# A new static order of stages on every engine of a two-layer graph network kernel

### What does this kernel compute?

```python
# layer 0, H = 8 heads of 32
e = einsum('whqd,whkd->whqk', q, k)
e = where(e >= 0, e, 0.2 * e)
attn = softmax(where(adj > 0, e, NEG))
h = layernorm(attn @ v, g1, b1)
x = layernorm(concat([h, features]) @ Wffn.T, g2, b2) + features
# layer 1
attn = softmax(q @ k.T / sqrt(32))
for r in range(4):
    out = out + (attn * (adj == r)) @ v_r
x = ln(x + out @ Wo + bo, g1, beta1)
x = ln(x + gelu(x @ W1 + b1) @ W2 + b2, g2, beta2)
```

### Which lines change?

The lists of the five engines are laid out anew. Every engine has the same parts as before, with the same instructions and waits; their order, and the lag of some (the number behind the slash), differ. The whole of the diff:

```diff
--- before.py
+++ after.py
@@ -68,28 +68,28 @@
 
 ORDER_TEXTS = {
     "PE": """
-A0.0/1 A1.1.2/3 A1.1.3/3 Z1/3 T0.4/1 v1.0/2 T0.5/1 W1/3 T0.6/1 S1.1/2 T0.7/1 v1.1/2 A0.1/1 X1/3 o0/1 v1.2/2
-F1.0/3 v1.3/2 H1.1/2 N0/1 F1.1/3 k0/0 L0.0/1 T1.1/2 q0/0 L0.1/1 F1.2/3 R0.0/0 A1.0.0/2 A1.0.1/2 A1.0.2/2
-A1.0.3/2 v0/0 x1/1 F1.3/3 T0.0/0 k1/1 q1/1 T0.1/0 F2.0/3 S1.0/1 F2.1/3 F2.2/3 H1.0/1 F2.3/3 T0.2/0 T1.0/1
-T0.3/0 A1.1.0/2 A1.1.1/2 R0.1/0
+T1.0/2 T0.1/1 A1.1.0/3 A1.1.1/3 R0.1/1 T0.2/1 A1.1.2/3 Z1/3 T0.3/1 A1.1.3/3 A0.0/1 S1.1/2 T0.4/1 v1.0/2
+T0.5/1 W1/3 T0.6/1 T0.7/1 v1.1/2 A0.1/1 H1.1/2 X1/3 o0/1 v1.2/2 F1.0/3 T1.1/2 v1.3/2 N0/1 F1.1/3 k0/0 L0.0/1
+L0.1/1 q0/0 F1.2/3 R0.0/0 A1.0.0/2 A1.0.1/2 A1.0.2/2 A1.0.3/2 x1/1 v0/0 k1/1 q1/1 F1.3/3 S1.0/1 T0.0/0
+F2.0/3 F2.1/3 F2.2/3 H1.0/1 F2.3/3
 """,
     "DVE": """
-R0.5/1 S0.5/1 R0.6/1 W1/3 S0.6/1 R0.7/1 S0.7/1 v1.0/2 r1/3 S1.4/2 S1.5/2 X1/3 v1.1/2 S1.6/2 O0/1 v1.2/2
-S1.7/2 N0/1 H1.1/2 T1.0/2 T1.1/2 v1.3/2 T1.2/2 m0/0 T1.3/2 F0/1 V1/2 R0.0/0 S0.0/0 Y0/1 R0.1/0 R0.2/0 T1.4/2
-S0.1/0 x1/1 T1.5/2 S0.2/0 R0.3/0 T1.6/2 S1.0/1 S1.1/1 S1.2/1 S1.3/1 H1.0/1 S0.3/0 T1.7/2 r2/3 m1/1 Y1/3
-R0.4/0 S0.4/0
+H1.1/2 X1/3 v1.1/2 O0/1 v1.2/2 N0/1 T1.0/2 T1.1/2 T1.2/2 T1.3/2 F0/1 m0/0 v1.3/2 Y0/1 R0.0/0 R0.1/0 V1/2
+S0.0/0 R0.2/0 x1/1 S0.1/0 R0.3/0 T1.4/2 T1.5/2 S1.0/1 S1.1/1 S1.2/1 S1.3/1 H1.0/1 S0.2/0 T1.6/2 T1.7/2
+S0.3/0 m1/1 r2/3 R0.4/0 R0.5/0 S0.4/0 R0.6/0 R0.7/0 S0.5/0 S0.6/0 Y1/3 S0.7/0 W1/2 S1.4/1 v1.0/1 S1.5/1
+S1.6/1 r1/2 S1.7/1
 """,
     "ACT": """
-S1.3/2 H1.0/2 S0.3/1 T0.2/1 T1.0/2 T1.1/2 T1.2/2 T1.3/2 T0.3/1 o0.0/1 S0.4/1 V1/3 S0.5/1 T0.4/1 S0.6/1
-T0.5/1 S0.7/1 T0.6/1 T0.7/1 S1.4/2 o0.1/1 S1.5/2 X1/3 S1.6/2 F1.0/3 H1.1/2 N0/1 S1.7/2 F1.1/3 k0/0 T1.4/2
-T1.5/2 T1.6/2 q0/0 T1.7/2 F1.2/3 S0.0/0 x1/1 v0/0 S0.1/0 T0.0/0 F1.3/3 k1/1 q1/1 S0.2/0 T0.1/0 S1.0/1 S1.1/1
-S1.2/1
+S0.1/1 S1.0/2 S1.1/2 S1.2/2 S1.3/2 T0.0/1 H1.0/2 S0.2/1 T1.0/2 T1.1/2 T1.2/2 T1.3/2 T0.1/1 S0.3/1 T0.2/1
+T0.3/1 S0.4/1 V1/3 o0.0/1 S0.5/1 T0.4/1 S0.6/1 T0.5/1 S0.7/1 T0.6/1 T0.7/1 S1.4/2 S1.5/2 o0.1/1 H1.1/2 X1/3
+S1.6/2 S1.7/2 F1.0/3 N0/1 T1.4/2 F1.1/3 k0/0 T1.5/2 T1.6/2 q0/0 T1.7/2 x1/1 S0.0/0 F1.2/3 v0/0 k1/1 q1/1
+F1.3/3
 """,
     "POOL": """
-X1/3 F0/1 Y0/1 r2/3 Y1/3 r1/2 O0/0 b1/1 e0/0
+Y1/3 e0/0 b1/1 r1/2 X1/2 O0/0 F0/0 Y0/0 r2/2
 """,
     "SP": """
-load_xT/0 load_adj/0 load_adjT/1 load_xTf/0 load_x/0 Y1/3
+load_adjT/1 load_xT/0 load_adj/0 load_x/0 load_xTf/0 Y1/3
 """,
 }
 ORDERS = {engine: [(name.split(".")[0], *map(int, name.split(".")[1:]), int(lag))
```

### What did one profiled run look like?

One profiled execution on the slowest core, in us unless ns is written; L12 is line 12 of the kernel. 1 busy time (PEld: TensorE's weight loads), 2 busy tenths in 40 slices (PEclk: granted clock), 3 DMA queues, 4 the chain that ended last, 5 costly groups with the idle time before them and its releaser, 6 DMA issues. The chain is left out here.

```text
span 4059.3 us, 88315 instructions
## 1 busy us (share of the span) xinstructions
PE 3704.0 (91%) x30720; PEld 2800.8 (69%) x30720; DVE 3533.2 (87%) x7491; ACT 2881.9 (71%) x7226; POOL 973.6 (24%) x778
## 2 busy tenths in 40 slices
PE   6899999999999999999999999999999999999997
PEld 4677667677677677677776776767767767767765
DVE  4888898998998988989888889899899898998994
ACT  4677777777777777777766767777777777777773
POOL 0122222222222222222222122222222222222221
PEclk7999999999999999999999999999999999999999
DMA  3000001000000000000000000000000000000000
GB/s 99 19 27 31 21 26 31 21 26 25 26 26 21 28 28 21 28 28 21 26 29 20 28 21 26 31 21 26 24 28 26 21 28 28 21 28 28 21 21 9
DMA packets 113439, 107.93 MB, mean 27 GB/s; under 512 B 9216, under 2 KB 113152, under 8 KB 113408
## 3 DMA queue, kind: packets, MB, share of 16 engines
q1 hardware_dynamic: 110736, 107.51, 8.7%
q10 hardware_dynamic: 2672, 0.01, 0.0%
HBM read 90.71 MB, written 16.78 MB: 26 GB/s over the span
## 5 line engine op out<-in xcount | busy, mean ns | idle before, releaser
L662 DVE TENSOR_TENSOR A<-PT,M 128x2048 f32<-128x2048 f32 x512 | 1220.6, 2394 | 9.2 <-PE O L711 4.0
L427 ACT ACTIVATE P<-P 128x256 f32<-128x256 f32 x1024 | 516.2, 510 | 114.8 <-DVE P L584 113.8
L343 POOL TENSOR_TENSOR rs_b<-ve_b,minus_half 128x2 f32<-128x2 f32 x128 | 111.6, 872 | 1853.0 <-DVE ve_b L543 1853.0
L711 PE MATMUL G<-at,w_sb 128*128 128x256 f32 x2048 | 512.6, 395 | 4.6 <-ACT gT L519 3.5
L711 PE MATMUL O<-A,V 128*32 128x256 f32 x8192 | 479.9, 381 | 2.0 <-DVE A L662 2.0
L711 PE MATMUL G<-w_sb,gT 128*128 128x256 f32 x2048 | 479.7, 382 | 1.9 <-ACT gT L519 1.9
L488 ACT ACTIVATE SC<-SC,nb 128x256 f32<-128x256 f32 x1024 | 461.2, 455 | 9.4 <-DVE nb L640 8.5
L576 DVE CUSTOM_DVE_ANT_0 P<-SC,negm 128x256 f32<-128x256 f32 x1024 | 387.0, 419 | 92.9 <-issue 92.9
L584 DVE SCALAR_TENSOR_TENSOR P<-P 128x514 f32<-128x514 f32 x512 | 459.0, 897 | 9.0
L711 PEld LDWEIGHTS G<-at,w_sb 128*128 128x128 f32 x2048 | 389.9, 198 | 69.8 <-ACT at L511 15.3
L711 PEld LDWEIGHTS G<-w_sb,gT 128*128 128x128 f32 x2048 | 374.2, 190 | 66.4 <-issue 20.6
(11 more groups left out here) (120 smaller groups left out, 7641.9 us busy)
## 6 DMA issues: line engine op xcount, KB each, us to landing
xT<-in_xT SPq DMA_DIRECT2D x64, 256.0 KB, 2.9
adj_in<-in_adj SPq DMA_DIRECT2D x64, 256.0 KB, 3.1
xTf<-in_xT SPq DMA_DIRECT2D x64, 256.0 KB, 2.7
xb<-in_x SPq DMA_DIRECT2D x64, 256.0 KB, 2.7
adjT_in<-in_adjT SPq DMA_DIRECT2D x64, 256.0 KB, 3.6
out_x<-r SPq DMA_DIRECT2D x64, 256.0 KB, 2.2
w_sb<-in_L_gnn_W SPq DMA_DIRECT2D x2, 1024.0 KB, 9.6
A<-in_L_gnn_Wv SPq DMA_DIRECT2D x4, 256.0 KB, 7.4
```

The lines of the kernel that those rows point to most:

```text
L343: nc.gpsimd.tensor_tensor(rs[:, :], var[:, :], minus_half[:, :], ALU.pow).then_inc(rstd_ready, 1)
L427: last = nc.scalar.activation(pb[:, 0:N], pb[:, 0:N], ACT.Exp, bias=pb[:, N:N + 1], scale=-1.0, accum_out=sum0[:, t, u:u + 1])
L662: nc.vector.tensor_tensor(A1[:, :, q, :, :], probs, M1[:, :, :, :], ALU.mult).then_inc(A1_ready, 1)
L711: return nc.tensor.matmul(out_, lhsT, rhs, start=start, stop=stop)
```

### How long did it take before?

| | |
|---|---|
| time, median of 3 runs | 4073.65 us (4059.08 to 4079.59) |
| profiled execution: time, span | 4060.83 us, 4059.3 us |
| mean granted TensorE clock | 0.984 |
| PE busy | 3704.0 us (91%) |
| DVE busy | 3533.2 us (87%) |
| ACT busy | 2881.9 us (71%) |
| POOL busy | 973.6 us (24%) |
| DMA | mean 27 GB/s |

### What did the forecast say?

The prediction took TensorE to set the pace with VectorE close behind; half of 4.3 us of waits, 2.15 us for some 60 graphs, is 129 us: 4074 - 129 = 3945 us, range 3860 to 4045 us.

### What happened to the run time?

The edit saved 7.6% of the run time.

The kernel took 3759.34 us after the change (median of 4 runs, 3758.73 to 3768.21) against 4074.66 us before: ratio 0.9237, 95% interval 0.9209 to 0.9266, or 7.6% faster. The change was forecast to bring 129 us; it brought 315 us between the medians, and 301 us between the two profiled executions (4060.83 and 3759.66 us).

What follows compares the result with a forecast made beforehand.

Steps and rivals of the forecast that it cites:

- TensorE sets the pace, VectorE behind it: Steady state: of 61.00 us, about one graph, TensorE busy 56.52 us, VectorE 54.89 us; at most 4.5 us per graph to win.
- Two waits of TensorE: TensorE waits 2.4 us per graph for shift and 1.9 us for GpSimd's x, together 4.3 us, nearly all its idle time.
- Only half of the 4.3 us would come back: Other waits close up behind in fixed orders on four engines, so 2.15 us for each of some 60 graphs, 129 us.
- All of it would give about 3815 us: Upper case of the gain: the whole 4.3 us of TensorE's waits per graph comes back, about 3815 us.
- The collision: GpSimd's 128x512 stages slow VectorE's SBUF-only instructions: normalisation pair 2.31 against 0.73 us, cast into shift 1.23 against 0.17 us.
- The way to a slower kernel: New wait at N0 behind v1.2 or at v1.3 costs TensorE 1 us more per graph: about 4135 us; chance of slower 0.09.

### Why was the prediction right in its mechanism and wrong in its size?

**The main cause.** The change made the kernel 7.6% faster because the new lists keep GpSimd's 128x512 elementwise operations away from VectorE's instructions that use SBUF alone; where they met, VectorE's instructions were slowed and GpSimd's sum x came late for TensorE. With those operations cut to 4 of 256 columns the old lists took 3699.95 us instead of 4061.72 us, and the new lists 3757.45 us, as good as the 3759.34 us that they took with full operations. The gain is all there without any new list once the traffic is gone, and the new lists leave nothing measurable of its cost.

**TensorE sets the pace, VectorE behind it: right.** TensorE was idle 4.36 us per graph before and 0.80 us after; the time per graph fell from 61.42 to 57.17 us.

**Two waits of TensorE, 2.4 us per graph for shift (the row shift of layer 1's softmax, cast by VectorE) and 1.9 us for x (the sum by which GpSimd's stage Y0 ends layer 0), would shrink: right, both went.** With GpSimd's list alone reordered the wait for shift was gone and the kernel took 3936.61 us; with GpSimd's part of Y0 cut to 4 of 256 columns as well, the wait for x went too, and it took 3743.29 us. Putting GpSimd's old order back into the changed kernel alone cost 81 us (3840.06 us). The two waits make 4.3 us, and 4.25 us came back per graph; that the figures agree so closely is in part luck. The 4.3 us went, a new wait of 0.8 us came, and TensorE's own modelled busy time fell by 0.69 us, for which no run gives the reason.

**Only half of the 4.3 us would come back, as other waits close up behind them: wrong, and this is the step that failed.** The forecast took 2.15 us per graph; 4.25 us came back, 3.56 us of it as idle time of TensorE. Nothing in the trace stood behind that half. The waits behind were small: the only new one of TensorE's is 0.8 us per graph for the transposed probabilities of layer 0, and it stays at 0.8 us when GpSimd's operations are cut to 4 columns. A likely reason, not shown by a run of its own, is VectorE's busy time. The collisions lengthened VectorE's work from 49.9 to 55.2 us per graph, in a graph of 61.4 us. Once that was gone, VectorE had over 7 us of slack per graph against TensorE's 0.8 us, and small misfits could be taken up there. The kernel with GpSimd's old order put back fits this: VectorE was busy 4.6 us more per graph, and the graph took 1.16 us more. That the new spacing has a cost of its own is true but small: with GpSimd's operations cut to 4 columns the new lists are 1.5% slower than the old.

**All of it would give about 3815 us: too high by 56 us.** That sum took 60 graphs at 4.3 us, 258 us, and nothing else. From first to last, 63 intervals of 4.25 us give 268 us; a stretch of the kernel before with a granted clock of 0.96, in which a graph took up to 64.7 us, gives some 22 us more, draining 11 us, and the last 14 us are the difference between the profiled execution of the kernel before and its median. Runs of the kernel before near 4077 us showed a mean granted clock of 0.979, those near 4060 us 0.984.

**The collision was read on one side only.** The forecast counted TensorE's wait for x but spoke only of GpSimd slowing VectorE. It is mutual. With the old lists, GpSimd's operations cut to 4 columns and a power on 128x4 elements put ahead of each to keep it busy, VectorE ran undisturbed (50.0 us busy per graph), and yet the kernel took 3835.51 us, not 3700: a mask product of 2.29 us held a GpSimd power of 1.0 us up to 2.99 us, x came late, and TensorE waited 1.84 us per graph. Of the cost of the collisions, some 228 us went with the slowing of VectorE (about 25 us of it in the stretch at the lower granted clock) and 136 us with the late x, in this order of undoing.

**The way to a slower kernel did not come about.** The forecast priced a new wait behind v1.2 or v1.3 at 1 us more than the collisions, 4135 us in all. The normalisation N0 behind v1.2 waits only 0.2 us per graph for its reciprocal root, and no wait of TensorE for v1.3, behind the four mask products, is listed from 2000 to 2366 us.

**Still open:** why the granted clock of the kernel before fell in one stretch and not in others. With GpSimd's new list alone it was 0.98 in all steady stretches read and TensorE idled 1.9 us per graph for x; with the old lists and such powers on GpSimd TensorE idled 1.8 us at the same place with a granted clock of 1.00. No run here was made to tell that.

### What carries over to other kernels?

Compare the same VectorE instruction across the trace: where one takes 1.23 us in one place and 0.17 us in another, look at what GpSimd does beside it, and price both sides, the slowed VectorE instruction and the GpSimd result that comes late. When a new order takes away real busy time (here 5.3 us of VectorE's per graph) and TensorE's waits trace back to it, count the whole of those waits as the likeliest case and take something off only for a new wait that can be named. Before laying out all lists anew, narrow the suspected operations to a few columns once, which leaves work out and serves for timing only: the time with the old lists shows how much there is to win, the time with the new ones what the new order itself costs.

### What did the runs show of the hardware?

- Who comes first holds the other. A mask product of 2.29 us kept its time while the GpSimd sum that started 0.27 us behind it took 3.14 us instead of 1.28 us; the leaky step that then met the sum took 1.75 us instead of 0.69 us.
- Small instructions suffer too: the cast of 128x8 elements took 1.23 us beside a GpSimd operation of 1.31 us, which is the wait for its end. The timeline of the kernel before:

```profile
2014.42 1.31 POOL L385 TENSOR_TENSOR x2b<-r,rep_L_gnn_g 128x512 f32<-128x512 f32 x1
2014.53 1.23 DVE L647 CAST shift<-nb 128x8 fp32r<-128x8 f32 x1
```

- Both end within 0.03 us of each other, at 2015.73 and 2015.76 us.
- It is traffic and not GpSimd's busy time that slows VectorE: begun beside powers on 128x4 elements, 1.0 to 1.2 us long each, VectorE's P took 0.70 us, a pair of normalisations 0.73 us and two mask products (A) 4.50 us, as alone. GpSimd's powers, in turn, were held up by A, from 1.0 to 2.99 us. The Trainium skill ("SBUF — State Buffer", Who interferes with whom) has the first comer keep the pair for its whole instruction; for VectorE's A these rows agree, for the power on GpSimd they do not, as far as its span in the profile can be trusted.
- VectorE's R0, which reads its scores from PSUM, took 0.42 us beside a GpSimd 128x512 operation, and all 1024 of them in the kernel before took between 0.410 and 0.426 us, whatever GpSimd did.
